# Six late down projections in three passes of rounded parts, with GpSimd held back for VectorE's subtractions

## What was changed

Units 25 to 30 (`FINE`), which belong to the second sequence, get their down projection in three passes of rounded parts in place of one float32 matmul. For this:

- ScalarE rounds the six units' down weights once (`round_down`, 128x768, after the gate of unit 20), and VectorE subtracts to get the low part (`split_down`, 128x768, after unit 21's work).
- For each of the six units, ScalarE rounds the weighed hidden slot into a free slot (`round_hidden`), and VectorE subtracts in place (`split_hidden`).
- GpSimd's weighing of units 27, 28, 30, 31 and 32 waits until VectorE has made 1, 2, 3, 4 and 5 of these subtractions (`SPLIT_BEFORE`).
- GpSimd's `k_set_apart` of n = 0 waits for the second `split_maxima`.

The new tensors lie over memory that is no longer in use (`wd_hi` over `xt_raw`, `wd_lo` over the routing's small tiles, the high parts over ring slots 17 to 22).

```diff
+FINE = range(25, 31)
+FINE_TILES = slice((FINE.start - UNITS) * P, (FINE.stop - UNITS) * P)
+SPLIT_DOWN_AT = 21
+SPLIT_BEFORE = {27: 1, 28: 2, 30: 3, 31: 4, 32: 5}
...
+        def high_part(k):
+            return hidden_r[:, PER * TILES + 1 + FINE.index(k), :]
...
@@ GpSimd
+                if k in SPLIT_BEFORE:
+                    pool.wait_ge(hidden_split, SPLIT_BEFORE[k])
                 slot = hidden[:, place(k), :]
...
+                if n == 0:
+                    pool.wait_ge(max_split, 2)
                 k_set_apart(n + APART - 1)
@@ ScalarE
+            def round_down():
+                act.wait_ge(wd_in, 16)
+                act.wait_ge(has_xt, 1)
+                act.wait_ge(score_full, BANK_READY["values", B - 1])
+                act.copy(wd_hi, wd[:, FINE_TILES]).then_inc(down_rounded, 1)
+            def round_hidden(k):
+                act.wait_ge(summed, UNITS - 1)
+                act.wait_ge(weighted, weighted_before(k))
+                act.copy(high_part(k), hidden[:, place(k), :]).then_inc(hidden_rounded, 1)
...
+                if k == SPLIT_DOWN_AT - 1:
+                    round_down()
...
             for n in range(NG - 1):
-                for p in range(5):
-                    exponentials(n, p)
+                if n == 0:
+                    round_more(2)
+                    for p in range(3):
+                        exponentials(n, p)
+                    round_more(3)
+                    exponentials(n, 3)
+                    round_more(1)
+                    exponentials(n, 4)
@@ VectorE
+            def split_down():
+                dve.wait_ge(down_rounded, 1)
+                dve.wait_ge(misc_free, MISC_FREE["wt", 0])
+                V.tensor_tensor(wd_lo[:, :], wd[:, FINE_TILES], wd_hi.bitcast(F32), ALU.subtract).then_inc(down_split, 1)
+            def split_hidden(k):
+                dve.wait_ge(hidden_rounded, FINE.index(k) + 1)
+                V.tensor_tensor(hidden_r[:, place(k), :], hidden[:, place(k), :], high_part(k).bitcast(F32), ALU.subtract).then_inc(hidden_split, 1)
...
-            for r in range(4):
-                maximum(1, r)
+                if k == SPLIT_DOWN_AT:
+                    split_down()
+            split_more(2)
+            maximum(1, 0)
+            maximum(1, 1)
+            split_more(2)
+            maximum(1, 2)
+            split_more(1)
+            maximum(1, 3)
+            split_more(1)
@@ TensorE, down(k)
+                if k in FINE:
+                    at, low = tile(FINE.index(k)), hidden_r[:, place(k), :]
+                    pe.wait_ge(down_split, 1)
+                    pe.wait_ge(hidden_split, FINE.index(k) + 1)
+                    pe.matmul(ffn_ps[:, :], wd_hi[:, at], high_part(k), start=False, stop=False)
+                    pe.matmul(ffn_ps[:, :], wd_lo[:, at], high_part(k), start=False, stop=False)
+                    pe.matmul(ffn_ps[:, :], wd_hi[:, at], low, start=False, stop=k == SOON - 1).then_inc(summed, 1)
+                    return
                 pe.matmul(ffn_ps[:, :], wd[:, tile(u)], hidden[:, place(k), :], start=u == 0, stop=k in (UNITS - 1, SOON - 1)).then_inc(summed, 1)
```

More of the change, by code:

```diff
@@ L148, in program @@
         x_rows = held("x_rows", [P, ALL_TILES, D])
-        xt_raw = held("xt_raw", [D, B, S])
+        with ExitStack() as inner:
+            xt_raw = inner.enter_context(nc.sbuf_tensor("xt_raw", [D, B, S], F32))
+        wd_hi = held("wd_hi", [P, B * S], F32R)[:, 0:len(FINE) * P]
         xt_hi, xt_lo = held("xt_hi", [D, B, S], F32R), held("xt_lo", [D, B, S], F32R)
@@ L174, in program @@
         UNITS_APART = S // P
-        hidden = held("hidden", [P, HIDDEN_RING, S])
+        with ExitStack() as inner:
+            hidden = inner.enter_context(nc.sbuf_tensor("hidden", [P, HIDDEN_RING, S], F32))
+        hidden_r = held("hidden_r", [P, HIDDEN_RING, S], F32R)
         weights = [hidden[:, n * PER:(n + 1) * PER, :] for n in range(TILES)]
@@ L216, in program @@
         with ExitStack() as inner:
+            inner.enter_context(nc.sbuf_tensor("below", [P, B * P], F32))
+            wd_lo = inner.enter_context(nc.sbuf_tensor("wd_lo", [P, len(FINE) * P], F32R))
+        with ExitStack() as inner:
             def late(name, shape, dt=F32):
@@ L247, in program @@
         summed = sem("summed")
+        down_rounded, down_split = sem("down_rounded"), sem("down_split")
+        hidden_rounded, hidden_split = sem("hidden_rounded"), sem("hidden_split")
         ffn_free = sem("ffn_free")
@@ L711, in move_second_half, with round_more @@
                 act.copy(sums_t[:, columns], half_sums_ps[1]).then_inc(sums_moved, 1)
+            fine = iter(FINE)
+            def round_more(count):
+                for _ in range(count):
+                    round_hidden(next(fine))
             for n in range(NG - 1):
-                for p in range(5):
-                    exponentials(n, p)
+                if n == 0:
[6 more added lines that the diff above has]
+                    exponentials(n, 4)
+                else:
+                    for p in range(5):
+                        exponentials(n, p)
                 if n:
@@ L1026, in _, with split_more @@
                         set_apart(0, [j], k_rows, C_OWN, k_apart, k_apart_full[0])
-            for r in range(4):
-                maximum(1, r)
+                if k == SPLIT_DOWN_AT:
+                    split_down()
+            fine = iter(FINE)
+            def split_more(count):
+                for _ in range(count):
+                    split_hidden(next(fine))
+            split_more(2)
[6 more added lines that the diff above has]
+            split_more(1)
             for n in range(NG - 1):
```

## The computation

```python
xn = layernorm(x)                                  # x: (16, 512, 128)
# attention: 16 heads of 8, causal, ALiBi slopes, softmax
y = softmax(q @ k.T / sqrt(8) + slope * (key - query), causal) @ v @ Wo.T + bo
# mixture of experts: 32 experts of inner width 64, top 8 within the best 2 of 4 groups
u_e = silu(xn @ gate_e.T) * (xn @ up_e.T)          # 64 wide, for each expert e
final = sum_e w[t, e] * (u_e @ down_e.T)           # w is 0 outside the 8 chosen
shared = (silu(xn @ sg.T) * (xn @ su.T)) @ sd.T    # inner width 128
out = x + y + final + shared
```

## Where the time went without the edit

| | |
|---|---|
| time, 3 runs | median 172.65 us (171.31 to 173.22) |
| profiled execution | 171.47 us |
| its span, slowest core (4) | 169.7 us |
| the other cores' spans | 168.6 to 169.4 us |
| TensorE busy | 164.1 us, 97% |
| VectorE, ScalarE, GpSimd busy | 108.2, 98.0, 92.8 us |

### Its profile

How to read it: one execution, slowest core, us unless ns; L and a number is a source line. 1 busy time by engine, 2 the same in 40 slices (tenths; PEclk the granted TensorE clock), 3 DMA queues, 4 the chain that set the end, 5 groups by cost and what they waited for, 6 DMA issues and landing times.

```text
span 169.7 us, 3097 instructions; the slowest of 8 cores (168.6 to 169.7 us)
## 1 busy us (share of the span) xinstructions
PE 164.1 (97%) x1048; PEld 106.4 (63%) x1048; DVE 108.2 (64%) x220; ACT 98.0 (58%) x194; POOL 92.8 (55%) x114
## 2 busy tenths in 40 slices
PE   5999999999999999999999999999999999999993
PEld 2386888886776555656554545666666767653852
DVE  1687888799745644571155363898989789861232
ACT  3367855534571512314533038399999999998640
POOL 4245471593056478999999550254746474352410
PEclk9999999999999999999999999999999999999999
DMA  4898988378327479998886555000000000000012
GB/s 97 202 262 197 290 105 89 50 153 169 75 95 211 100 191 241 235 220 216 227 215 134 101 101 94 4 0 0 0 6 0 4 0 0 4 0 0 4 62 64
DMA packets 12407, 17.90 MB, mean 105 GB/s; under 512 B 2600, under 2 KB 6184, under 8 KB 12200
## 3 DMA queue, kind: packets, MB, share of 16 engines
q1 hardware_dynamic: 11336, 15.58, 37.5%
q0 software_dynamic: 784, 2.00, 8.6%
q10 hardware_dynamic: 272, 0.13, 0.3%
HBM read 13.90 MB, written 0.66 MB: 86 GB/s over the span
## 4 chain that ended last, share of the span: by engine, by line
PE 68%; DMA 11%; DVE 7%; SPq 3%; ACT 3%; issue 3%; POOL 2%; DVEq 0%; POOLq 0%
PE sums_ps L1174 16%; PE sums_ps L1273 10%; PE quad L1225 6%; PE score_pair L1255 6%; DMA raw<-wt_rows 5%; PE quad L1093 5%; DMA raw<-in_wu 5%; PE quad L1095 4%; PE quad L1094 4%; PE quad L1204 4%; PE sums_ps L1089 2%; PE misc_ps L1255 2%; DVE hidden L878 2%; DMA wt_rows<-wt 2%; POOL hidden L488 1%
## 5 line engine op out<-in xcount | busy, mean ns | idle before, releaser
L488 POOL TENSOR_TENSOR hidden<-hidden,raw 128x512 f32<-128x512 f32 x32 | 39.8, 1280 | 5.5 <-DMA raw<-wt_rows 5.4
L544 POOL TENSOR_SCALAR_AFFINE_SELECT hidden<-hidden 128x512 f32<-128x512 f32 x32 | 19.9, 635 | 36.1 <-ACT hidden L697 36.1
L697 ACT ACTIVATE hidden<-score_pair 128x512 f32<-128x512 f32 x54 | 30.6, 599 | 14.7 <-PE score_pair L1255 8.9
L922 DVE TENSOR_REDUCE parts<-quad 128x4 f32<-128x1024 f32 x28 | 33.5, 1216 | 5.1 <-PE quad L1225 3.8
L585 ACT ACTIVATE hidden<-quad 128x512 f32<-128x512 f32 x34 | 19.8, 597 | 26.1 <-PE quad L1095 21.4
L878 DVE TENSOR_TENSOR hidden<-quad,hidden 128x512 f32<-128x512 f32 x34 | 23.1, 687 | 17.5 <-PE quad L1095 8.9
L1174 PE MATMUL sums_ps<-hidden,wd 128*128 128x512 f32 x66 | 31.6, 605 | 0.1
L1093 PE MATMUL quad<-xt_hi,gate_up 128*128 128x512 f32 x66 | 27.9, 422 | 0.3 <-DVE hidden L878 0.2
L1095 PE MATMUL quad<-xt_lo,gate_up 128*128 128x512 f32 x66 | 26.1, 395 | 0.0
L1094 PE MATMUL quad<-xt_hi,gate_up 128*128 128x512 f32 x66 | 26.0, 394 | 0.0
L1225 PE MATMUL quad<-gate_up,kq_rows 64*128 64x512 f32 (+1 forms) x84 | 24.9, 404 | 0.1
(11 more groups left out here) (168 smaller groups left out, 221.6 us busy)
## 6 DMA issues: line engine op xcount, KB each, us to landing
raw<-wt_rows SPq DMA_DIRECT2D x30, 256.0 KB, 4.8
kq_rows<-kq_split SPq DMA_DIRECT2D x36, 64.0 KB, 2.3
wd<-in_wd SPq DMA_DIRECT2D x1, 1088.0 KB, 9.7
raw<-in_wg SPq DMA_DIRECT2D x3, 256.0 KB, 6.2
raw<-in_wu SPq DMA_DIRECT2D x3, 256.0 KB, 8.0
kq_rows<-in_fixed POOLq DMA_DIRECT2D x4, 192.0 KB, 5.1
kq_rows<-kq_split POOLq DMA_DIRECT2D x12, 64.0 KB, 3.9
raw<-wt_rows SPq DMA_DIRECT2D x4, 128.0 KB, 3.0
```

The costliest lines, as they stand in the source:

```text
L488: pool.tensor_tensor(slot, slot, spread[:, c % SPREAD_RING, r % CHUNK, :], ALU.mult).then_inc(weighted, 1)
L697: act.activation(weight_pieces(chunk, pair), score_pieces(chunk, bank("score", n, p)), ACT.Exp).then_inc(score_free, 1)
L922: V.tensor_reduce(out[:, (4, 5, 3, None, 2)[r], :], ps.rearrange("p a (m k) -> p (a m) k", m=PAIRED), AX.X, ALU.max, negate=True).then_inc ...
```

## Measured

Change in run time: -0.46%.

The changed kernel takes **171.27 us** (median of 20 runs, 170.52 to 173.52), the kernel before beside it 171.91 us (20 runs, 170.80 to 174.93): a ratio of 0.9954 [0.9933, 0.9975]. That is 0.6 us less by the medians and 0.8 by the ratio. In a second session, with 12 runs, it was 171.46 against 171.84, ratio 0.9981 [0.9961, 1.0001], an interval that just takes in no change. So it is faster by 0.2 to 0.5%, less than the 1% that a measurement of a few runs can tell from no change. The forecast was 171.7 in a frame where before is 172.65, a ratio of 0.9945.

What follows compares the result with a forecast made beforehand. TensorE, busy 21.0 of 21.0 us around the changed downs, was taken to bound the kernel. Six downs save 0.97 us, all else costs nothing: 172.65 - 0.97 = 171.7 us, range 170.6 to 173.2.

Steps and rivals of the forecast that it cites:

- The saving: Six changed downs on TensorE: each 0.696 us in three passes instead of 0.858, together 0.97 us less.
- upper bound of 1.29: Six changed downs: the saving in us if a rounded pass costs half a float32 row, 0.214 us.
- the lower of 0.7: Six changed downs: the saving in us if each group's first pass costs 0.32 instead of 0.232, losing 0.3.
- No saving, by the lengths of the rows: Rival on the six downs: row lengths, not starts, are the price, so TensorE saves nothing; 172.6 us, chance 0.08.
- The later groups: TensorE's groups at 106 to 153 us: as long as before, 47.0 us, so the saving moves all that follows.
- Unit 21: Weights' split at units 20 and 21: costs TensorE nothing; `hide` of unit 22 within 0.1 of 50.22.
- The rival of the lost port: At unit 21, GpSimd's subtraction at 49.70 goes first; TensorE stalls some 1.8 us, 0.4 given back; 173.1 us, chance 0.07.
- The ring behind 86 us: Weighing, rounding and subtraction of the six units on three engines: ready in time, smallest margin 0.9 us, cost nothing.
- with VectorE first at 88.35: Handover in the six units' work: VectorE goes ahead of GpSimd; subtractions end between 88.3 and 98.2, last weighing at 99.4.
- the second rival: A tie in the six units' work goes to GpSimd; VectorE runs 1.2 us later, TensorE loses about 0.6; 172.3, chance 0.20.
- The set-apart wait: GpSimd's setting apart held back for the split maxima: without it three small instructions come 0.6 us late; gains nothing itself.
- The ring falls behind: Rival: five subtractions each wait a whole weighing, maxima turned 3.0 us late; 174.7 us, chance 0.05.

Runs made afterwards that it cites:

- e1: Changed kernel with units 25 to 30 brought down by one float32 matmul each again, all else kept: 172.29 us, ratio 1.0016 to the kernel before.
- e2: Changed kernel without the middle pass (low weights by high hidden) of the six downs: 170.58 us, ratio 0.990 to the kernel before, three runs.
- e6: Changed kernel with unit 31 also in three passes, seven units in all: 170.81 us, ratio 0.9921 to the kernel before.
- e9: Changed kernel with seven units and the weights' split moved to ahead of unit 29: 171.67 us, ratio 0.9976 to the kernel before.
- e7: Changed kernel with the down weights' rounding and subtraction one unit later (22): 171.99 us, ratio 0.9998 to the kernel before.
- e8: Changed kernel with the weights' split moved to ahead of unit 29: 170.92 us, ratio 0.9928 to the kernel before; repeated, 172.0 us, 0.9943.
- e5: Changed kernel without any of GpSimd's new waits, on subtractions and on split maxima: median 177.47 us, eight of twelve runs at 176.1 to 179.4.
- e4: Changed kernel without only the setting apart's wait for the split maxima: 171.58 us, ratio 0.9983 to the kernel before.
- e3: Changed kernel without the weighings' waits on the subtractions, the setting apart's wait kept: median 177.71 us, seven of ten runs at 177.0 to 179.1.
- e10: A further run whose change and time the text does not give; two of its cores had TensorE waits of 1.2 us.

## Review

### Why the prediction was right, and where its steps missed

**The number.** The forecast of 171.7 stood on a median of three runs, 172.65, that was 0.7 us above the 171.91 of the 20 runs. From 171.91 the same sum gives 170.9, and 171.27 was measured. So less was gained than forecast, while the time came out under the number: that it came within 0.4 us of 171.7 is in part luck. The range, 170.6 to 173.2, is wide beside the 0.97, and the mechanism is to be judged by what follows.

**The saving.** Forecast 0.97 us, measured 0.96 in the stretch on all cores. e1 takes it back, e2 gives 0.232 for a pass, and e6 adds 0.16 for a unit. The upper bound of 1.29 (0.214 a pass) and the lower of 0.7 both fall: a first pass of a group does cost 0.34, but a group of float32 downs has the same surcharge (e1), so nothing was to be deducted.

**No saving, by the lengths of the rows.** This rival falls with the same numbers.

**The later groups.** 47.0 us as forecast, to 0.01. That TensorE is busy in 46.70 of these 47.00 us is what let the whole saving through.

**Unit 21.** Forecast: `hide` of unit 22 within 0.1 of 50.22; it was at 50.14, and GpSimd's instruction at 49.70 gave way. The step "it costs nothing on TensorE" is less certain. The stretch's 0.96 became 0.66 by mean span in one session, 0.2 to 0.5% by the ratios; e1 puts the rest of the change at +0.3, and the two sessions at unit 29 give back 0.3. That speaks for a cost of about 0.3 us here. Against it speak e6, which has this work and by mean span keeps all that its stretch saves, and e9, which on the changed kernel's own chip gains nothing from the move. It stays open. The rival of the lost port is real, as e7 shows, with one step off: its price. I had TensorE stalled for 1.8 less 0.4; e7 gives 0.77 against the changed kernel, and 1.1 against e8, which ran on e7's chip.

**The ring behind 86 us.** The step "with VectorE first at 88.35" failed on six of the eight cores: the tie went to GpSimd, on core 0 by 0.02 us at 87.98. On cores 3 and 6 VectorE was first, and their stretch is the same 14.08. Where the tie was lost, the subtraction took 1.81 instead of 0.7, and yet the second rival, 172.3, did not come about, since TensorE kept its full list. What it rested on, that everything on VectorE is 1.2 later from there to the end, was wrong: GpSimd's next weighing waited for that subtraction, so the two were in step again, and VectorE stood idle for 1.47 us ahead of 96.82, waiting for TensorE, which took the delay up. The last weighing ended at 97.7, forecast 99.4, and the maxima were split at 100.90, forecast 101.1. `turn_maxima` stood at 102.44 and not at 101.7, because the whole stretch began at 88.35 in place of 87.62, behind the DMA.

**The set-apart wait.** The mis-sized term: "without it the small instructions would come 0.6 late". e5 and e4 show them ending 0.06 us or more in time on every core that no train held, and a loss of 0.06 us in what follows. The wait is spare room, not a need.

**The ring falls behind.** I had argued against it that "the new waits keep GpSimd quiet at five places". e3 and e5 show this to be the whole case: without the waits it came in 7 of 10 and 8 of 12 runs, with them in no profiled execution. One run of e2 has a core at 172.6 us and a clock of 0.98 (174.33 us in all) that could be such a train; no trace of it was kept. Its price was wrong, though. I took one weighing for each of five subtractions, 3.0 us; it was a single subtraction held for the whole train, and TensorE's clock with it, 6 to 7 us.

**The size.** The two sessions give -0.8 and -0.3 us by the ratios, both short of the forecast -0.97; the mean of the spans, -0.66. The scatter of the spread weights' DMA, 0 to 2.0 us on any core, sits in the slowest core's time and was in no term of the sum. The sum put the work ahead of the stretch at nothing: there the change lost 0.3 us or none, and the runs do not settle which.

### What to carry to other kernels

Price a matmul by the distance of starts in a run of its like, and check it on a stretch that no DMA releases: here that stretch told 0.16 us apart, when two sessions of the whole time lay 0.5 us apart for one kernel. When VectorE instructions with two SBUF inputs are put among GpSimd's, look at what GpSimd has queued back to back, not at one instruction: waits of 0.7 us, in time that GpSimd has, are the price of safety. And a median that is fine in one execution is not enough for such an edit: a third of e3's and e5's runs showed nothing.

### What the runs showed of the hardware

- A VectorE subtraction of 128x512 from SBUF takes 0.68 us alone, 1.81 behind one weighing, and 8.98 behind a train of seven and a mask, with no entry between them (8.55 and 9.00 us on two cores of e3); elsewhere VectorE got in at every boundary (1.20 us each, three times, in e9).
- TensorE idle from 92.0 to 97.3 had its granted clock at 0.50 from 96 to 100 and at 1.00 again from 104 on. So a stall of 5.3 us cost 7.3 (e5). Behind one of 1.74 us the granted clock was 0.72 from 60 to 64 us, which cost 1.5 us more (e4); behind one of 1.2 us it stayed at 1.00 (e10).
- A float32 matmul of 128x512 is 0.858 us from start to start, a pass of rounded parts 0.232, three passes 0.696 (the kernel before; the pass also by e2).
